# One stage for the nodes and the experts of a graph network layer

**Profile.** How to read it: one execution, slowest core, us unless ns; L and a number is a source line. 1 busy time by engine, 2 the same in 40 slices (tenths; PEclk the granted TensorE clock), 3 DMA queues, 4 the chain that set the end, 5 groups by cost and what they waited for, 6 DMA issues and landing times. The chain is left out here.

```text
span 3341.1 us, 73606 instructions
## 1 busy us (share of the span) xinstructions
PE 2813.6 (84%) x19780; PEld 1925.1 (58%) x19780; DVE 1623.7 (49%) x5914; ACT 1353.6 (41%) x4318; POOL 1967.5 (59%) x2065
## 2 busy tenths in 40 slices
PE   7998888888887888888888878687757999999998
PEld 5654444444444444444444445365536888888887
DVE  6455555555555555555555555497771111111111
ACT  4444444444444444444444444344442222222222
POOL 2267777777777777777777777578861222222222
PEclk9999999998999999998998999855558999999999
DMA  6578888888888888888888888544436666666664
GB/s 201 174 204 242 242 247 240 247 243 248 238 246 245 241 244 246 239 243 248 240 245 244 246 238 245 158 136 130 133 125 201 187 188 186 181 182 179 184 187 104
DMA packets 329712, 701.53 MB, mean 210 GB/s; under 512 B 43352, under 2 KB 188911, under 8 KB 329508
## 3 DMA queue, kind: packets, MB, share of 16 engines
q0 software_dynamic: 152896, 456.70, 50.0%
q1 hardware_dynamic: 176740, 244.04, 23.9%
HBM read 632.64 MB, written 67.94 MB: 210 GB/s over the span
## 5 line engine op out<-in xcount | busy, mean ns | idle before, releaser
L244 POOL DMA_INDIRECT e_kv<-d_kv,e_idx x1566 | 1491.2, 952 | 558.7 <-issue 453.3
L456 PE MATMUL psK<-consts,e_kv 128*128 128x128 f32 x3132 | 539.1, 298 | 194.1 <-DMA e_kv<-d_kv,e_idx 190.8
L1729 POOL DMA_INDIRECT out<-f_y,f_whose x112 | 173.4, 1548 | 648.5 <-DVE f_y L1782 634.7
L456 PEld LDWEIGHTS psK<-consts,e_kv 128*128 128x128 f32 x3132 | 350.9, 147 | 336.2 <-issue 301.6
L1748 ACT ACTIVATE f_hT<-f_psH,f_b 128x256 f32<-128x256 f32 x448 | 212.1, 473 | 590.0 <-PE f_psH L1826 589.4
L1826 PE MATMUL f_psH<-f_xT,f_w 128*128 128x256 f32 x1792 | 397.5, 380 | 1.4 <-DVE f_xT L1768 1.4
L1816 PE MATMUL f_psY<-f_w,f_hT 128*128 128x256 f32 x1792 | 396.1, 379 | 0.0
L341 DVE COPY e_kT<-psK 128x384 f32<-128x384 f32 x522 | 287.3, 550 | 207.2 <-PE psK L456 205.8
L1826 PEld LDWEIGHTS f_psH<-f_xT,f_w 128*128 128x128 f32 x1792 | 342.0, 191 | 47.9 <-DMA f_w<-in_W 1.7
L1816 PEld LDWEIGHTS f_psY<-f_w,f_hT 128*128 128x128 f32 x1792 | 336.6, 190 | 43.0
L283 ACT COPY e_qb<-QT 64x32 f32 x1044 | 229.3, 220 | 305.3 <-issue 286.3
(11 more groups left out here) (261 smaller groups left out, 4194.8 us busy)
## 6 DMA issues: line engine op xcount, KB each, us to landing
f_w<-in_W SPq DMA_DIRECT2D x112, 1024.0 KB, 8.2
e_rows<-d_feat SPq DMA_DIRECT2D x174, 288.0 KB
e_kv<-d_kv,e_idx POOLq DMA_INDIRECT x1566
d_accs<-e_accs SPq DMA_DIRECT2D x87, 195.0 KB
f_xs<-d_xs SPq DMA_DIRECT2D x56, 258.0 KB, 2.8
d_kv<-p_kv SPq DMA_DIRECT2D x48, 256.0 KB, 2.0
p_x<-in_x SPq DMA_DIRECT2D x49, 128.0 KB, 2.4
n_v<-d_kv SPq DMA_DIRECT2D x49, 128.0 KB, 2.7
```

Source lines behind the costliest of these rows:

```text
L244: pool.indirect_dma_start(out=kv[g.slot][:, t, :], out_offset=None, in_=kv_dram[:, :], in_offset=bass.IndirectOffsetOnAxis(ap=idx[g.slot][ ...
L456: mm = pe.transpose(psK[:, half, t * P:(t + 1) * P], kv[a.slot][:, third * TS + t, half * P:(half + 1) * P], ident)
L1729: pool.indirect_dma_start(out=out[:, :], out_offset=bass.IndirectOffsetOnAxis(ap=whose[c.slot][:, a:a + 1], axis=0), in_=y[c.slot][:, a, : ...
```

**Old kernel.**

| what | before |
|---|---|
| median of 3 runs | 3344.01 us (3343.24 to 3348.31) |
| profiled execution | 3342.91 us, span 3341.1 us |
| TensorE (PE) busy | 2813.6 us, 84% |
| VectorE (DVE) busy | 1623.7 us, 49% |
| ScalarE (ACT) busy | 1353.6 us, 41% |
| GpSimd (POOL) busy | 1967.5 us, 59% |

**Task.**

```python
x = x + gnn(layernorm(x), edge_index, edge_type)        # attention over the edges
    # msgs = where(deg > 0, agg, V);  out = msgs @ Wo + bo
    # layernorm(out + node_features) * gamma + beta
x = x + ffn(layernorm(x))
    # probs = softmax(xt @ Wr + br);  top_p, top_idx = top_k(probs, 2)
    # xe = layernorm(xt) * ln_g[e] + ln_b[e]
    # h = gelu(xe @ W1[e] + b1[e]);  y = h @ W2[e] + b2[e]     # 256 -> 1024 -> 256
    # out = sum over the two experts of weight * y
```

**Modification.**

`after_edges` and `experts` become one function, `finish`, with 81 unrolled steps. Step s takes tile s in, and from step 24 on it also starts expert block s - 24. After every seventh tile, from the fourteenth on, VectorE lists the blocks of 256 rows that are full by then; part-filled ones are listed with the last tiles. Several rings of buffers get shorter, the second normalised copy of a row goes, ScalarE makes the normalised rows, and transposes of two tiles are copied together. In `prepare`, GpSimd makes the edge codes instead of VectorE, and some loads come in another order. The core of the diff:

```diff
@@ prepare @@
+            pool.wait_ge(s_wkv, 16)
...
+            pool.wait_ge(s_set, N_MID)
+            for c, (g0, n) in enumerate(chunks):
+                pool.wait_ge(s_e[c], 16 * 4)
+                for a in range(2):
+                    then(pool.tensor_copy(epos[0:n, :], edge[c][0][0:n, a, :]))
...
+                    then(pool.tensor_scalar(feat[c][0:n, a, 1, :], epos2[0:n, :], -1.0, None, ALU.max))
+                    then(pool.tensor_copy(feat[c][0:n, a, 0, :], edge[c][1][0:n, a, :]))
...
-                        link(dve.tensor_scalar(feat[c][0:n, a, 1, :], epos2[0:n, :], -1.0, None, ALU.max))
-                        yield
-                        link(dve.tensor_copy(feat[c][0:n, a, 0, :], edge[c][1][0:n, a, :]))
...
@@ finish @@
+TILE_OPS = dict(A=4, B=4, C=5, D=2, E=1)
+BATCH_OPS = dict(R=16, S=15, T=23)
+NK = NT // RN
+GUARDED = RN * 2 + 9
+FIRST = GUARDED + 1
+LASTSTEP = FIRST + NB
+KEEP = 20
...
+    STEPS = range(0, LASTSTEP + 1)
+    R_AT, S_AT, T_AT = 4, 5, 6
...
@@ sync @@
+                g = block(s - GUARDED)
+                if g is not None:
+                    i, k = g % RE, batch_of(g)
+                    if g == 0 or batch_of(g - 1) != k:
+                        hold(sp, s_b["T"], k * BATCH_OPS["T"])
+                        for j in range(RX):
+                            sp.wait_ge(s_sc[j], 32 * counted((k + 1) * B, j, RX))
...
@@ scalar @@
+                busy = s <= NT + 2 or k is not None
+                if busy and (k is not None or s > FIRST):
+                    act.preload_act_table(ACT.Sqrt)
...
+                g = block(s - FIRST)
+                if g is not None:
+                    if g == 0:
+                        act.wait_ge(s_cv, 2)
+                    if busy or g == 0:
+                        act.preload_act_table(ACT.Gelu)
...
@@ vector @@
+                parts = [itertools.chain(started("B", 1, projected), started("C", 1, attended)),
+                         started("A", 0, messages), started("D", 2, second), started("E", 3, routed)]
...
+                k = batch(s, T_AT)
+                if k:
+                    lists = chain(s_b["T"], (k - 1) * BATCH_OPS["T"], BATCH_OPS["T"], listed(k))
+                    parts = parts[0:2] + [lists] + parts[2:4] + [lists] + parts[4:] + [lists]
                 while parts:
                     parts = [p for p in parts if next(p, "end") != "end"]
...
@@ tensor @@
+            for s in STEPS:
+                g, c = block(s - FIRST), block(s - FIRST - 1)
...
+                    for a in range(DC):
+                        for t in range(A2):
+                            mm = pe.transpose(psT[:, a * BT + t * P:a * BT + (t + 1) * P],
+                                              xs[g % RE][:, t, a * P:(a + 1) * P], ident)
+                    mm.then_inc(s_T, 1)
+                if c is not None:
+                    second_half(c, 0)
+                turn(s)
+                if c is not None:
+                    second_half(c, 1)
+                project(s)
+                count(s)
+                if g is not None:
+                    pe.wait_ge(s_w1[g % RE], (g // RE + 1) * 16)
+                    pe.wait_ge(s_xT, g * DC + DC)
+                    for f in range(FC):
...
+                            mm = pe.matmul(psH[:, f // 2 % 2, f % 2 * BT:(f % 2 + 1) * BT],
+                                           w1[g % RE][:, a, f * P:(f + 1) * P],
+                                           xT[g % 2][:, a, :], start=a == 0, stop=a == DC - 1)
+                        mm.then_inc(s_h, 1)
```

More of the change, by code:

```diff
@@ L645, in _ @@
             load(0)
+            with nc.allow_non_contiguous_dma("a vector down the partitions"):
+                sp.dma_start(cols[:, QC, :], down("query")).then_inc(s_kb, 16)
+            sp.dma_start(consts[:, :], io["consts"]).then_inc(s_c, 16)
+            sp.dma_start(wkv[:, :, 0:D], halves("Wk")).then_inc(s_c, 16)
+            sp.dma_start(rowbk[:, :], across("bk")).then_inc(s_kb, 16)
             load(1)
-            sp.dma_start(consts[:, :], io["consts"]).then_inc(s_c, 16)
-            sp.dma_start(wkv[:, :, 0:D], halves("Wk")).then_inc(s_wkv, 16)
             sp.dma_start(wkv[:, :, D:2 * D], halves("Wv")).then_inc(s_wkv, 16)
             load(2)
-            with nc.allow_non_contiguous_dma("a vector down the partitions"):
-                sp.dma_start(cols[:, QC, :], down("query")).then_inc(s_kb, 16)
-            sp.dma_start(rowbk[:, :], across("bk")).then_inc(s_kb, 16)
             load(3)
@@ L702, in _, with then @@
                     GE - 1:GE, E // GE - 1:E // GE]).then_inc(s_seq, 16)
-            pool.memset(zero[:, :], 0.0).then_inc(s_zero, 1)
+            count = [0]
+            def then(ins):
+                count[0] += 1
+                ins.then_inc(s_feat, 1)
+                pool.wait_ge(s_feat, count[0])
             pool.memset(ends[:, IT - 1, :], 0).then_inc(s_zero, 1)
+            pool.memset(place[:, :, :], 0.0).then_inc(s_zero, 1)
             pool.wait_ge(s_zero, 2)
@@ new lines, in setup @@
+                while now[0] < AT_COLS:
+                    yield
+                dve.wait_ge(s_w, 16 * 7)
+                dve.wait_ge(s_pb, 2)
+                link(dve.tensor_tensor(cols[:, BV, :], cols[:, BV, :], psS[:, D:D + DC], ALU.add))
+                link(dve.tensor_tensor(bqc[:, :], cols[:, BQ, :], psS[:, D + DC:D + 2 * DC], ALU.add))
+                while now[0] < AT_BO:
+                    yield
+                dve.wait_ge(s_pb, 4)
+                dve.tensor_tensor(biaso[:, :], psR[0:1, 0:D], rowbo[:, :], ALU.add)
@@ L864, in setup @@
                 yield
[L865 to L869, removed]
                 dve.wait_ge(s_src, 16 * 5)
                 dve.tensor_copy(endsf[:, :, :], ends[:, :, :]).then_inc(s_back, 1)
+                while now[0] < AT_MISS - 1:
+                    yield
+                dve.wait_ge(s_feat, N_FEAT)
+                link(dve.tensor_reduce(misfit[:, 0:MF], place[:, :, :], AX.X, ALU.max))
                 yield
+                link(dve.tensor_scalar(misfit[:, 0:MF], misfit[:, 0:MF], float(W), None, ALU.is_ge))
+                link(dve.tensor_reduce(misfits[:, 0:1], misfit[:, :], AX.X, ALU.add))
+                assert count[0] == N_MISS and now[0] <= AT_MISS, now
+                yield
+                dve.wait_ge(s_zero, 4)
                 link(dve.tensor_tensor_scan(keys[:, :], steps[:, 0, :], steps[:, 1, :], 0.0, ALU.mult, ALU.add))
@@ L1216, in sem, with ring @@
         return ctx.enter_context(nc.semaphore(name))
[L1218 to L1232, removed]
+    def ring(name, n, shape, dt=F32):
+        return [sb(f"n_{name}{i}", shape, dt) for i in range(n)]
+    B, RL, RS, RX = RN, 6, 3, 4
+    A2 = BT // P
+    RE = 3
+    x, v = ring("x", RL, [P, D]), ring("v", RL, [P, D])
+    agg = ring("agg", RL, [P, 2, 2 * ROW])
+    own, xn, xb, msg, y = (ring(n, RS, [P, D]) for n in ("own", "xn", "xb", "msg", "y"))
+    turned = ring("turned", RS, [P, 2, DC, P])
+    x1 = ring("x1", RX, [P, D])
+    h2 = ring("h2", KEEP, [P, D])
+    x2 = [ring(f"x2{k}", RX, [P, XW]) for k in range(2)]
+    den = ring("den", RS, [P, 2, H])
+    lone = ring("lone", RS, [P, H])
+    st = ring("st", RS, [P, 12])
+    mv = sb("n_mv", [P, NT, 2])
+    rs = sb("n_rs", [P, NT])
+    nb = sb("n_nb", [P, NT])
+    r2 = sb("n_r2", [P, 4, NT])
     gap = sb("n_gap", [P, B])
@@ L1285, in after_edges @@
+    s_h2 = sem("ns_h2")
+    s_mh = sem("ns_mh")
     s_x2 = sem("ns_x2")
     s_pm = sem("ns_pm")
+    s_ph = sem("ns_ph")
     s_po = sem("ns_po")
-    s_ph = sem("ns_ph")
     s_pl = sem("ns_pl")
     s_pr = sem("ns_pr")
-    s_end = sem("ns_end")
-    s_xn = sem("ns_xn")
-    LAG = dict(A=0, M=1, B=2, C=3, D=4, L=5, E=6, R=7, S=8)
-    SCAT = 6 + LAG["S"] + 1
-    SOON = 3
-    table = dram["accs"].rearrange("(q a) x -> q (a x)", a=2)
-    def chain(dve, name, count, ops):
-        assert len(ops) == CHAINS[name], (name, len(ops))
-        for k, op in enumerate(ops):
-            alone = isinstance(op, tuple)
-            if k and alone:
-                hold(dve, s_c[name], count + k)
-            elif k:
-                dve.wait_ge(s_c[name], count + k)
-            (op[0] if alone else op)().then_inc(s_c[name], 1)
-            yield
+    s_k = sem("fs_k")
@@ new lines, in finish @@
+    s_cp = sem("fs_cp")
+    s_cv = sem("fs_cv")
+    s_r = [sem(f"fs_r{i}") for i in range(RE)]
+    s_w1 = [sem(f"fs_w1{i}") for i in range(RE)]
+    s_w2 = [sem(f"fs_w2{i}") for i in range(RE)]
+    s_y = sem("fs_y")
+    s_T = sem("fs_t")
+    s_xT = sem("fs_xT")
+    s_h = sem("fs_h")
+    s_g = sem("fs_g")
+    s_p = sem("fs_p")
+    s_e = sem("fs_e")
+    SETS, SETUP = 8, 12
+    STEPS = range(0, LASTSTEP + 1)
+    tile = lambda t: t if 0 <= t < NT else None
+    block = lambda b: b if 0 <= b < NB else None
@@ L1311, in after_edges @@
+    batch = lambda s, lag: (s - lag) // B if (s - lag) % B == B - 1 and 0 <= (s - lag) // B < NK else None
```

(217 more changed lines are left out.)

683 lines of the change are left out of this document (262 added, 421 removed).

**Outcome.** The edit saved 2.7% of the run time.

The changed kernel takes 3255.5 us (median of 8 runs, 3251.39 to 3258.42) against 3343.37 us before. The ratio is 0.9733, 95% interval 0.9723 to 0.9744. The forecast was 3280 us. The profiled execution has a span of 3249.5 us, 91.6 us less than before.

The account below looks back on a forecast made before the run. TensorE was taken to bound the expert stretch. Terms of 228, 473, 415 and 10 us made 1126 against 1188 before; with 2 us for edge codes, 64 us go, giving 3280 us, range 3235 to 3325.

Parts of the forecast that it names:

- TensorE bounds the expert blocks, and a tile's work hides under them: Expert stretch: TensorE busy without a gap at full clock, 14.3 us a block; 27 of 56 blocks move beside tiles, hiding vector work.
- The new loop makes a tile alone dearer: Steps 0 to 23, node work alone: about 9.5 us a tile instead of 6.9, so 24 steps take 228 us.
- The mixed steps: Steps with node work and an expert block: 17.5 us each with some waiting, 473 us for 27.
- Between the last edge matmul and the first tile: Start of the new stage: start and clock rise counted as 10 us.
- The blocks behind the tiles: End of the kernel: the 29 expert blocks left take 415 us.
- The four terms: New stage: 228 us tiles alone, 473 mixed steps, 415 blocks left, 10 start and clock rise; 1126 against 1188 before.
- The 48 us in which TensorE was empty between nodes and experts: Between node stage and experts: the change removes this stretch of last routing, block list and first weights, some 48 us.
- Making the edge codes on GpSimd: First stage, mostly filled by TensorE: edge codes leaving VectorE counted as 2 us.
- ScalarE's two table switches: Mixed steps: switches at 1.28 us each and waits could hold steps at 20.5 us, about 3360 us; slower by over 0.2%: 0.09.

**Why the time fell, and by more than forecast.**

The kernel became 88 us faster, 3255.5 against 3343.4 us, where a gain of 64 us had been forecast (3280 us). The cause is that 27 of the 81 steps run node work and an expert block together (25 of them take in a tile, the last two finish the last tiles). With the blocks held back until the last tile was done, and all else as changed, the kernel took 3406.1 us: the overlap is worth 149 us, and without it the new order is 59 us slower than the old one. The net, 90 us, is what was measured.

- **"TensorE bounds the expert blocks, and a tile's work hides under them" held.** In mixed steps TensorE is busy 99.6 of 100 us at full clock. A mixed step takes 16.8 us, a block alone 14.3 us, a step with a tile alone 8.2 us on average, so a mixed step saves 8.2 + 14.3 - 16.8 = 5.7 us; 27 of them make 154 us, near the 149 us measured (5.5 us and 149 us with the 17.0 us that the 27 took on average).
- **Two things make that saving.** A tile alone goes round a loop of TensorE, VectorE and ScalarE in which each waits for the others, at half clock (1.2 GHz). Beside a block the waits are filled with expert matmuls, and the tile's own matmuls run at full clock (the projection's 405 ns instead of 674). When matmuls that nobody reads raised the clock of the tile steps, the loop fell from 7.64 to 5.69 us. I estimate from this that some 2 us of the 5.7 are the clock and the rest the hidden waits. TensorE's own time agrees: of the 7.64 us it waits 2.68 (1.95 for VectorE, 0.73 for ScalarE) and works 4.96, and in a mixed step the same tile adds 2.5 us. With such matmuls in both kernels the overlap is still worth 134 us. An exact split stays open, since the clock reached only 0.80 to 0.93 in those steps.
- **"The new loop makes a tile alone dearer" held, but its size was wrong, and this is the step that failed.** The forecast put 9.5 us on each of the 24 first steps, 228 us in all. They took 196.7 us (2158.1 to 2354.8 us), 8.2 us each against 6.9 before: 7.64 us as a rule, up to 10.4 us in steps with the choice of experts or the block list, which the forecast did not count apart, and 11.0 us in the last, where TensorE waited 5.3 us for the first block's rows. The pieces of the rule are projection 3.23, VectorE 2.42, transposes 1.08, copy 0.59, hand-overs 0.32. The forecast had the router's product of 1 us in series, but VectorE does not wait for it: its first operation starts 0.6 us before that product ends. It also had VectorE at 2.8, transposes at 1.3 and hand-overs at 0.7. The loop was thus put 1.9 us too high, 45 us over 24 steps; the longer steps took back 13 us, so the term missed by 31 us. Two slips hid a part of it, and that is luck: the pieces as forecast add up to 9.7 us and not 9.5, and the longer steps were not counted.
- **The mixed steps were put at 17.5 us and took 17.0 on average** (459.1 us for 27, the first of them still at half clock), 14 us less than forecast: a plain mixed step has no wait on TensorE and takes 16.8 us, and the last two, with no new tile, take 14.9 us each.
- **Two terms went the other way.** Between the last edge matmul and the first tile lie 17.4 us, where 10 had been counted with the clock's rise. The blocks behind the tiles took 420.8 us, not 415. The four terms together make 1094 us, not 1126. The stretch that they replace took 1185.7 us in the trace before (2142.8 to 3328.5 us), close to the 1188 of the forecast. The difference, 92 us, is about that of the two profiled executions; the medians are 88 us apart.
- **The 48 us in which TensorE was empty between nodes and experts did close.** Without overlap, too, blocks begin right behind the last tile; by the code, lists of full blocks exist by then. But there the longer tile steps eat this up and 59 us more, so closing the 48 us alone brings no gain.
- **Making the edge codes on GpSimd moved nothing that can be measured.** With the old first stage put back the kernel took 3256.5 us; the 2 us of the forecast are within the scatter.
- **ScalarE's two table switches, the way in which it might have become slower, are off the path, by a narrow margin.** With two more loads in each mixed step, 2.56 us, the step grew by 0.84 us and the kernel to 3279.0 us. In the changed kernel the normalised rows are ready 0.57 us before TensorE takes them. Each load takes 1283 ns; in the step shown it starts 0.02 us after the activation before it ends, and the next activation begins 0.01 us after its end. The Trainium skill, page "ScalarE: Activation LUTs", section "What ACT_TABLE_LOAD costs", gives about 1283 ns for the load and about 1380 ns more for a drain with every switch. The trace agrees with the first and shows no such gap, so the measurement decides: a switch costs 1.3 us in this kernel.

**What to carry to other kernels.**

Where one stage is full of matmuls and its neighbour is a loop through several engines, measure three steps: each alone, and both together; the number of steps that can be paired times the saving of one gives the gain. Measure the price of the new order by itself, with the pairing taken out: here 59 us of the 149 went back. In a loop through engines add only what the next operation waits for, not all that stands in the queue.

**What the hardware showed that was not expected.**

- In steps with a tile alone TensorE is busy 30.7 of 50 us, and its clock stays at 0.50 for some 190 us. With five unread matmuls more per step it is busy 42.8 of 50 us, the clock is 0.93, and the kernel is 24 us faster for more work.
- A second load of the same activation table right behind the first left no instruction in the trace, and the kernel took 3256.1 us, as without it. Whether the chip or the tools ahead of it dropped the load, the trace does not tell; either way the cost wasn't doubled. A load of another table in between does show, at 1.28 us.
